# Where three sequences' last layers run: between the last sequence's steps instead of inside the perceptron stages

## The chip, the cores and the metric

The kernel runs on one core of a Trainium2 chip. The metric is the device time of one execution in microseconds (us), as the median of several runs. The profiler records one further execution; its span runs from the first to the last recorded event of the core.

## What is computed

Four sequences of 256 positions with 256 features pass through four layers. Layers 0, 2 and 3 are adapters (each sequence picks its expert's weights), layer 1 is attention with two perceptrons. All matmuls are done on values split in a high and a low part.

```python
def adapter(x, W_down, b_down, W_up, b_up, gamma, beta):      # layers 0, 2, 3
    h = gelu(x @ W_down[role] + b_down[role])                 # 256 -> 128
    y = x + h @ W_up[role] + b_up[role]                       # 128 -> 256
    mean, var = y.mean(-1), y.var(-1)
    return (y - mean) * rsqrt(var + 1e-5) * gamma[role] + beta[role]

def layer1(x):                                                # V = 256, H = 1024
    attn_out = softmax((x @ Wq) @ (x @ Wk).T / 16) @ (x @ Wv) @ Wp + bp
    cms_out = gelu(attn_out @ cW1 + cb1) @ cW2 + cb2 + one_hot(code)
    modifier = gelu(concat(attn_out, cms_out) @ mW1 + mb1) @ mW2 + mb2
    return clip(x + cms_out + modifier, 0, 1)

x = adapter(layer1(adapter(x, L0)), L2); out = adapter(x, L3)
```

## The kernel before

All data stays on the chip between loads and stores. A table, `SCHEDULE`, lists steps in one order; each engine's program goes through that list and emits its own instructions of each step, so an engine never overtakes in the list, and engines meet only through semaphores. The steps that matter here, with the sequence (or layer and sequence) as digits:

- `x`, `adp`, `mn`, `w`: a piece of 128x512 of input or weights lands in a raw buffer (SyncE or ScalarE issues the load) and is split: the high part by one engine, the low part by one. `SPLITS` names the two engines of each piece (A ScalarE, V VectorE, P GpSimd; GpSimd does both where nothing is named).
- `D.lb` (down), `U.lb` (up), `N.lb`, `T.lb`, `F.lb`: the adapter `l` of sequence `b`. `D` is 6 matmuls of TensorE, then two gelus on ScalarE (L603, L604) and the low part on VectorE (L772). `U` is 4 transposes that add the residual (L1007), 4 matmuls on the high part (L1012) and 2 on the low part (L1016); then VectorE takes the statistics (L784, L788, L790) and GpSimd the power -1/2 (L587). `RB` adds the up bias to the residual. For layers 0 and 2, `N` writes the normalized rows (L804) and `T` turns them (L1029, then ScalarE L655 and L659, VectorE L833 or L837) as the next layer's input. For layer 3, `F` normalizes and scales on VectorE (L916 twice, L922 twice), and the result leaves by two stores.
- `MN`, `Y`, `V`, `S`, `E`, `PT`, `A`: attention. `H1`/`CMS` and `H2A`/`H2B`/`MOD` are the two perceptrons, 8 hidden tiles each, for sequences 0 and 1 together at first (512 columns), then one by one (256 columns). `END` is the last two tiles of the last sequence, first output half 0 and then half 1. `Z.bk` adds up and clips the layer's output half `k` (VectorE L901, L905, L906, L909).
- `WARM.n` is `n` matmuls of 128x512 on a buffer of zeros; nothing uses their result.

Six PSUM banks go round as a ring; a step takes the bank that comes free first by the list. Layer 2's output goes to `xmid[:, b % 2]` (two slots) and its full value to `full[:, b % 2]`, so layer 3 of sequence `b` has to be done before layer 2 of sequence `b + 2` is turned. Likewise `gb`, the last layer's scale and shift, has two slots. Since sequences 0 and 1 share those slots with 2 and 3, `D.30 U.30 F.30` and `D.31 U.31 F.31` stand among the perceptron steps of sequence 2, `D.32` before `END.0`, and `U.32 F.32` after it.

Of the kernel before, what the change touches and what calls it, by code (L numbers as in the profile page):

```python
# [5 lines left out]
P = 128  # L6
F32 = mybir.dt.float32
# [11 lines left out]
E = 3  # L19
# [44 lines left out]
H2B.27 D.32 MOD.25 END.0 Z.30 END.1 Z.31 U.32 D.23 U.23 N.23 WARM.8 T.23 F.32 D.33 U.33 F.33
# [25 lines left out]
A RB.01 RB.02  # L90
V RB.21
# [20 lines left out]
EARLY = "x.0 x.1"  # L112
# [28 lines left out]
ROWS_OF = {word: line.split()[0] for line in ROWS_ON.splitlines() for word in line.split()[1:]}  # L141
BIAS_OF = {word: line.split()[0] for line in BIAS_ON.splitlines() for word in line.split()[1:]}


def build(nc, roles, codes, xs, weights, adapters0, adapters, expert_rows, vecs, out):
# [93 lines left out]
    adp_slot = {i: n % ADP_SLOTS for n, i in enumerate(adp_pieces)}  # L239
    adp_before = {i: (adp_pieces[n - ADP_SLOTS] if n >= ADP_SLOTS else None) for n, i in enumerate(adp_pieces)}  # L240

    with ExitStack() as ctx:
# [25 lines left out]
        full = sb("full", [P, 2, KF, S])  # L268
        gb = sb("gb", [P, 2, 2, V])
# [31 lines left out]
        def up(i, tt):  # L301
# [7 lines left out]
        s_gb = [sem(f"gamma_beta_landed{i}") for i in range(2)]  # L309
# [11 lines left out]
                "z_lo", "F", "N_rows", "centred", "T_full", "CE_res")}  # L321
# [32 lines left out]
        def freed(step):  # L354
# [40 lines left out]

        def split_target(piece, part):
# [3 lines left out]
            if kind == "adp":  # L400
                return adp[:, part, adp_slot[i], :]
# [22 lines left out]
        def layer_in(l, b, part):  # L424
# [3 lines left out]
            return (xmid if l == 3 else xin)[:, part, b % 2]  # L428
# [63 lines left out]
        def _(sp):  # L492
# [31 lines left out]
            for piece in mine:  # L524
# [29 lines left out]
        def _(pool):  # L554
# [7 lines left out]
            for kind, i in ORDER:  # L562
# [18 lines left out]
                elif kind == "U":  # L581

                    n = li[i[0]]
                    if nth("U", i) == 1:
# [3 lines left out]
                        .then_inc(pool_rstd, 1)  # L588

        @block.scalar  # L590
        def _(a):
# [14 lines left out]
            for kind, i in ORDER:  # L606
# [31 lines left out]
                elif kind == "T":  # L638
# [580 lines left out]
```

## Time and profile before

| | us |
|---|---|
| median of 3 runs (lowest, highest) | 196.51 (196.32, 196.68) |
| the profiled execution | 194.99 |
| its span | 193.2 |
| TensorE matmul busy | 180.1 (93%) |
| VectorE busy | 120.4 (62%) |
| ScalarE busy | 102.8 (53%) |
| GpSimd busy | 45.9 (24%) |

The profiled execution took 1.79 us more than its span, and is 1.52 us below the median of the runs. Durations below are of its span.

### The profile page before, as it was taken

How to read it: one execution, taken by the hardware profiler on the slowest of the kernel's cores; microseconds unless marked ns; L12 is line 12 of the kernel's file. 1: busy time of each engine (PE TensorE's matmuls, PEld its weight loads, DVE VectorE, ACT ScalarE, POOL GpSimd, SP SyncE). 2: the span in 40 equal slices, each digit the busy share in tenths (PEclk: the TensorE clock that was granted, in tenths of full speed). 3: DMA queues.
4: the chain of work that ended last, by engine and by line, in shares of the span. 5: the costliest groups of instructions: out<-in, count | busy, mean ns of one | idle time of the engine just before them, and what ended most of it. 6: DMA issues, size and time to landing. Idle time of an engine off the chain costs nothing.

```text
span 193.2 us, 3214 instructions
## 1 busy us (share of the span) xinstructions
PE 180.1 (93%) x1112; PEld 159.8 (83%) x1112; DVE 120.4 (62%) x299; ACT 102.8 (53%) x208; POOL 45.9 (24%) x61
## 2 busy tenths in 40 slices
PE   5868999999999999999999999999999999998780
PEld 4648999998888878898888888898999999996560
DVE  1469888899575353353642795545984267738585
ACT  4284869966967332629574326735763433671030
POOL 4481654525041000190300040201050003402201
PEclk9999999999999999999999999999999999999967
DMA  3887244144626211032000000000004001100011
GB/s 111 266 250 278 90 107 150 28 137 124 213 59 168 54 54 54 0 112 55 0 0 3 0 2 0 0 2 3 0 3 109 0 3 56 54 3 2 0 45 63
DMA packets 7824, 12.84 MB, mean 66 GB/s; under 512 B 1136, under 2 KB 2176, under 8 KB 7808
## 3 DMA queue, kind: packets, MB, share of 16 engines
q1 hardware_dynamic: 7520, 12.11, 20.9%
q10 hardware_dynamic: 288, 0.52, 0.9%
q8 instruction: 9, 0.15, 0.3%
q14 instruction: 7, 0.06, 0.1%
HBM read 11.59 MB, written 1.05 MB: 65 GB/s over the span
## 4 chain that ended last, share of the span: by engine, by line
PE 87%; DVE 6%; POOL 3%; issue 1%; ACT 1%; DVEq 0%; POOLq 0%; ACTq 0%
PE ring L938 51%; PE acc L1135 11%; PE acc L1158 11%; PE ring L953 3%; PE ring L1012 3%; PE ring L1007 3%; PE ring L1029 2%; PE ring L1016 1%; POOL res L579 1%; DVE bn L784 1%; POOL rstd L587 1%; PE ring L1072 1%; DVE yn L804 1%; DVE attn L753 1%; DVE w L753 0%
## 5 line engine op out<-in xcount | busy, mean ns | idle before, releaser
L938 PE MATMUL ring<-attn,w 128*128 128x512 f32 (+1 forms) x240 | 48.6, 348 | 0.0
L603 ACT ACTIVATE hidden<-ring,sv 128x512 fp32r<-128x512 f32 (+1 forms) x40 | 24.2, 605 | 44.8 <-PE ring L938 33.8
L938 PEld LDWEIGHTS ring<-attn,w 128*128 128x128 f32 x240 | 39.2, 189 | 5.6
L867 DVE TENSOR_TENSOR hidden<-ring,hidden 128x512 fp32r<-128x512 f32 (+1 forms) x40 | 23.1, 581 | 30.9 <-ACT ring L604 30.8
L938 PE MATMUL ring<-cms,w 128*128 128x256 f32 (+1 forms) x144 | 25.5, 320 | 0.0
L1158 PE MATMUL acc<-hidden,w 128*128 128x256 f32 (+1 forms) x132 | 24.1, 322 | 0.0
L1135 PE MATMUL acc<-hidden,w 128*128 128x512 f32 x96 | 23.2, 391 | 0.0
L604 ACT ACTIVATE ring<-ring,sv 128x512 f32<-128x512 f32 (+1 forms) x40 | 22.9, 572 | 0.0
L938 PEld LDWEIGHTS ring<-cms,w 128*128 128x128 f32 x144 | 20.9, 191 | 2.0 <-DVE cms L878 0.3
L1158 PEld LDWEIGHTS acc<-hidden,w 128*128 128x128 f32 x132 | 19.9, 190 | 2.1 <-issue 0.2
L1135 PEld LDWEIGHTS acc<-hidden,w 128*128 128x128 f32 x96 | 17.7, 188 | 3.5
L573 POOL TENSOR_TENSOR w<-raw,w 128x512 fp32r<-128x512 f32 x9 | 10.6, 1193 | 32.9 <-DVE w L749 29.9
L587 POOL TENSOR_TENSOR rstd<-veps,mhalf 128x2 f32<-128x2 f32 x12 | 8.8, 733 | 37.9 <-DVE veps L790 37.7
L579 POOL TENSOR_SCALAR res<-res,bcol 128x256 f32<-128x256 f32 x10 | 5.7, 582 | 46.8 <-DVE xin L909 44.1
L573 POOL TENSOR_TENSOR adp<-raw,adp 128x512 fp32r<-128x512 f32 x9 | 10.9, 1210 | 23.2 <-DVE adp L749 18.3
L655 ACT ACTIVATE xmid<-ring,raw 128x256 fp32r<-128x256 f32 x16 | 8.3, 562 | 10.2 <-PE ring L1029 9.9
L603 ACT ACTIVATE act_h<-ring,raw 128x256 fp32r<-128x256 f32 x12 | 5.7, 474 | 12.8 <-PE ring L938 12.8
L753 DVE TENSOR_TENSOR w<-raw,w 128x512 fp32r<-128x512 f32 x15 | 11.1, 750 | 1.9 <-POOL w L569 1.8
L953 PE MATMUL ring<-hidden 128*128 128x512 f32 x24 | 8.3, 505 | 2.0 <-POOL hidden L559 2.0
L784 DVE BATCH_NORM_STATS2 bn<-ring 128x6 f32<-128x256 f32 x24 | 9.1, 419 | 1.6 <-PE ring L1016 1.6
L804 DVE TENSOR_SCALAR yn<-ring,mv,rstd 128x256 f32<-128x256 f32 x16 | 7.9, 537 | 2.8 <-POOL rstd L587 2.8
L1012 PE MATMUL ring<-adp,act_h 128*128 128x256 f32 x48 | 9.1, 314 | 0.0
(103 smaller groups left out, 275.0 us busy)
## 6 DMA issues: line engine op xcount, KB each, us to landing
raw<-in_weights SPq DMA_DIRECT2D x24, 256.0 KB, 2.9
raw<-in_adapters SPq DMA_DIRECT2D x8, 256.0 KB, 2.7
raw<-in_adapters SPq DMA_DIRECT2D x4, 261.5 KB, 2.9
gb<-in_expert_rows SPq DMA_DIRECT2D x4, 256.0 KB, 3.5
out_x<-res SPq DMA_DIRECT2D x8, 128.0 KB, 1.8
res<-in_xs ACTq DMA_DIRECT2D x2, 256.0 KB, 2.8
res<-in_xs SPq DMA_DIRECT2D x2, 256.0 KB, 4.9
full<-in_expert_rows SPq DMA_DIRECT2D x4, 4.0 KB
```

The costliest lines, as they stand in the source:

```text
L573: pool.tensor_tensor(split_target(i, LO), source(i), split_target(i, HI).bitcast(F32), ALU.subtract).then_inc(lo_sem["P"], 1)
L587: pool.tensor_tensor(rstd[:, n, i[1], :], veps[:, n, i[1], :], mhalf[:, :], ALU.pow)\
L603: a.activation(hi, src, ACT.Gelu, bias=bias).then_inc(done, 1)
L604: a.activation(whole, src, ACT.Gelu, bias=bias).then_inc(done, 1)
L753: v.tensor_tensor(split_target(i, LO), source(i), split_target(i, HI).bitcast(F32), ALU.subtract).then_inc(lo_sem["V"], 1)
L784: v.bn_stats(bn[:, b, tt, :], up(i, tt)).then_inc(dve_link, 1)
L867: v.tensor_tensor(hidden[:, m % HID_SLOTS, LO, 0:w], ring[bank_of[("H1" if phase == 0 else "H2A", i, 0)]][:, 0:w], hidden[:, m % HID_SLOTS ...
L938: ins = t.matmul(out, l, r, start=(start and n == 0), stop=(stop and n == len(todo) - 1))
L953: t.matmul(ring[bank_of[(kind, i, 0)]][:, :], hidden[:, 0, HI, 0:P], hidden[:, 0, HI, :], start=True, stop=True)
L1012: t.matmul(up(i, tt), act_h[:, k % 2, HI, tt * P:(tt + 1) * P], adp[:, q, adp_slot[i], KF * P:KF * P + V], start=False, stop=False)
L1135: ins = t.matmul(acc[:, ft, cols(CHUNKS[c])], w2[:, p, ht, ft * P:(ft + 1) * P], hidden[:, m % HID_SLOTS, q, 0:w], start=(ht == 0 and n == 0),
L1158: ins = t.matmul(sums(g, ft), w4[:, p, ht, ft * P:(ft + 1) * P], hidden[:, m % HID_SLOTS, q, 0:w], start=(first and not (one_bank(g) and ft)),
```

## The change

Layer 2's turned output of sequences 0 and 1 goes to `vv[:, part, b]`, a buffer of attention that is free by then, and its full value stays in `res`; `full` is gone, and `gb` has four slots. Two adapter pieces may also go into the two halves of `mn`. So nothing forces layer 3 of the first sequences ahead of the later ones any more, and the whole table is written anew, with another assignment of the splits. Both tables below are cut to the lines that the text speaks of; `LAST_ON` is empty, so `F` stays on VectorE throughout.

```diff
 SCHEDULE = """
-WARM.12 x.0 x.1 BC.0 RB.00 adp.00 adp.01 D.00 mn.0 BC.1 U.00 N.00 adp.02 RB.01 BC.2 x.2 D.01 mn.1 mn.3 mn.2
+WARM.11 RB.00 mn.0 x.0 adp.00 BC.0 adp.01 D.00 BC.1 x.1 mn.1 U.00 RB.01 x.2 D.01 mn.2 N.00 U.01 mn.3 MN.0
...
-H2B.27 D.32 MOD.25 END.0 Z.30 END.1 Z.31 U.32 D.23 U.23 N.23 WARM.8 T.23 F.32 D.33 U.33 F.33
+Z.31 END.0 D.32 END.1 U.30 D.23 U.32 U.23 WARM.3 F.32 D.31 N.23 U.31 WARM.3 T.23 F.31 D.33 F.30 U.33 F.33
 SPLITS = """
-AP mn.0 adp.02 w.5 w.4 w.0 adp.03 w.11 adp.22
-AV x.0 adp.00 x.2 mn.1 w.9 w.3 w.8 adp.31
+AP x.2 mn.2 w.6 w.4 w.7 w.16 w.17 w.15 adp.33
+AV x.1 mn.3 adp.31
...
+VV mn.0 x.0 adp.00 adp.01 adp.02 x.3 w.5 adp.20 adp.30
 BIAS_ON = """
-A RB.01 RB.02
-V RB.21
+A RB.00 RB.01 RB.20
-EARLY = "x.0 x.1"
+EARLY = "mn.0 x.0"
...
-    adp_slot = {i: n % ADP_SLOTS for n, i in enumerate(adp_pieces)}
+    slot_user = [None] * ADP_SLOTS + [("Y", max(range(B), key=lambda b: nth("Y", b))),
+                                      ("V", max(range(B), key=lambda b: nth("V", b)))]
...
-        full = sb("full", [P, 2, KF, S])
-        gb = sb("gb", [P, 2, 2, V])
+        gb = sb("gb", [P, B, 2, V])
...
-            return (xmid if l == 3 else xin)[:, part, b % 2]
+            if l == 3:
+                return turned_rows(2, b, part)
+            return xin[:, part, b % 2]
+
+        def turned_rows(l, b, part):
+
+            return vv[:, part, b] if l == 2 and b < 2 else xmid[:, part, b % 2]
...
             def gamma_beta(b):
-                if b >= 2:
-                    sp.wait_ge(dve["F"], 2 * nth("F", (3, b - 2)))
+                sp.wait_ge(pe["BC"], nth("BC", b))
...
                     if l == 2 and b < 2:
-                        a.wait_ge(pe["BC"], B)
-                        a.wait_ge(pe["S"], nth("S", b + 2))
-                        a.wait_ge(pe["V"], nth("V", b + 2))
+                        a.wait_ge(pe["A"], max(nth("A", c) for c in range(B) if nth("V", c) % 2 == b))
                     if l == 2 and b >= 2:
-                        a.wait_ge(pe["U"], nth("U", (3, b - 2)))
+                        a.wait_ge(pe["S"], nth("S", b))
+                        a.wait_ge(pe["V"], nth("V", b))
```

TensorE around the end of the perceptrons, before: D.32, the last MOD, END.0 and END.1 in one row, U.32, D.23, and the first rows of U.23.

```order
L938 MATMUL ring1<-xmid,adp 128x256 x6
L1158 MATMUL acc<-hidden,w4 128x256 x6
L1120 MATMUL acc<-hidden,w4 128x256 x12
L1007 MATMUL ring2<-ident,full 128x128 x4
L1012 MATMUL ring2<-adp,act_h 128x256 x4
L1016 MATMUL ring2<-adp,act_h 128x256 x2
L938 MATMUL ring5<-xin,adp 128x256 x6
L1007 MATMUL ring4<-ident,res 128x128 x2
```

And now: D.30 (from `vv`), the last MOD, END.0, D.32, END.1, U.30, D.23, and the first row of U.32.

```order
L987 MATMUL ring2<-vv,adp 128x256 x6
L1207 MATMUL acc<-hidden,w4 128x256 x6
L1169 MATMUL acc<-hidden,w4 128x256 x6
L987 MATMUL ring0<-xmid,adp 128x256 x6
L1169 MATMUL acc<-hidden,w4 128x256 x6
L1056 MATMUL ring3<-ident,res 128x128 x4
L1061 MATMUL ring3<-adp,act_h 128x256 x4
L1065 MATMUL ring3<-adp,act_h 128x256 x2
L987 MATMUL ring4<-xin,adp 128x256 x6
L1056 MATMUL ring5<-ident,res 128x128 x4
```

Behind END.0 there is now also D.32 and U.30 and, further down, D.31 and U.31 (D.30 stands one step ahead of END.0); ahead of it stood D.30, U.30, D.31, U.31 and D.32 before.

VectorE behind the last Z, before: statistics of U.32, the low part of D.23, statistics of U.23, the rows N.23, T.23 and F.32.

```order
L784 BN_STATS bn<-ring2 128x6 x2
L788 BN_AGGR mv<-bn 128x2 x2
L790 TENSOR_SCALAR veps<-mv 128x2
L772 TENSOR_TENSOR act_h<-ring5,act_h 128x256
L784 BN_STATS bn<-ring4 128x6
L784 BN_STATS bn<-ring3 128x6
L788 BN_AGGR mv<-bn 128x2 x2
L790 TENSOR_SCALAR veps<-mv 128x2
L804 TENSOR_SCALAR yn<-ring4,mv,rstd 128x256
```

And now, the stretch from the statistics of U.23 on: F.32, the low part of D.31, N.23, and the first row of U.31's statistics. Ahead of it stand the low part of D.32, the statistics of U.30, the low part of D.23 and the statistics of U.32.

```order
L830 BN_STATS bn<-ring1 128x6
L830 BN_STATS bn<-ring2 128x6
L834 BN_AGGR mv<-bn 128x2 x2
L836 TENSOR_SCALAR veps<-mv 128x2
L965 SCALAR_TENSOR_TENSOR res<-ring5,mv,gb 128x256 x2
L971 SCALAR_TENSOR_TENSOR res<-res,rstd,gb 128x256 x2
L818 TENSOR_TENSOR act_h<-ring4,act_h 128x256
L850 TENSOR_SCALAR yn<-ring1,mv,rstd 128x256
L850 TENSOR_SCALAR yn<-ring2,mv,rstd 128x256
L830 BN_STATS bn<-ring0 128x6 x2
```

N.23, on which T.23, D.33 and U.33 hang, now has a whole F and more ahead of it on VectorE.

VectorE at the start, before: the low parts of both x, BC.0, adp.00's low part, adp.01's high part, and D.00's low part.

```order
L753 TENSOR_TENSOR xin<-res,xin 128x512 x2
L764 COPY bcol<-ring1 128x8
L768 TENSOR_TENSOR bsum<-bcol,raw 128x2
L753 TENSOR_TENSOR adp<-raw,adp 128x512
L749 TENSOR_SCALAR adp<-raw 128x512
L772 TENSOR_TENSOR act_h<-ring2,act_h 128x256
```

And now: both parts of mn.0, x.0, adp.00 and adp.01, with BC.0 ahead of the last.

```order
L795 TENSOR_SCALAR w4<-raw 128x512
L799 TENSOR_TENSOR w4<-raw,w4 128x512
L795 TENSOR_SCALAR xin<-res 128x512
L799 TENSOR_TENSOR xin<-res,xin 128x512
L795 TENSOR_SCALAR adp<-raw 128x512
L799 TENSOR_TENSOR adp<-raw,adp 128x512
L810 COPY bcol<-ring1 128x8
L814 TENSOR_TENSOR bsum<-bcol,raw 128x2
L795 TENSOR_SCALAR adp<-raw 128x512
L799 TENSOR_TENSOR adp<-raw,adp 128x512
L818 TENSOR_TENSOR act_h<-ring2,act_h 128x256
```

The first sequence's splits moved to VectorE alone, and x.1 left the head of the queue.

## Rows read from the trace of the kernel before

**Rows 1.** Busy time by stretch: PE, PEld, DVE, ACT, POOL, clock, DMA share, GB/s.
```profile
15.60:43.40 27.80, 27.58 (x220) 26.43 (x221) 24.74 (x60) 22.11 (x47) 11.79 (x13) 1.00 0.41 120
174.40:193.20 18.80, 11.13 (x60) 8.78 (x59) 13.06 (x39) 2.75 (x6) 3.00 (x5) 0.85 0.09 28
```

**Rows 2.** Waits of PE from 40 to 160 us: waited for, total us, times, longest.
```profile
PE ring L938 <- DVE probT L841: 0.2, 1, 0.2
```

**Rows 3.** Chain that ended last, in order of time: start, us, what.
```profile
21.73 1.44 PE ring L938 x12
...
28.10 0.93 PE ring L953 x4
...
42.42 0.44 PE ring L1007 x4
42.85 0.48 PE ring L1012 x4
43.33 0.24 PE ring L1016 x2
```

**Rows 4.** Timeline of the start: start us, us, engine, what, [idle before, releaser].
```profile
1.99 5.19 PE L953 MATMUL ring<-hidden 128*128 128x512 f32 x12 [1.99 <-POOL hidden L559]
...
6.36 0.63 ACT L611 ACTIVATE adp<-raw 128x512 fp32r<-128x512 f32 x1 [2.32 <-DMA raw<-in_adapters]
...
7.71 0.68 DVE L753 TENSOR_TENSOR adp<-raw,adp 128x512 fp32r<-128x512 f32 x1
...
10.07 0.42 DVE L772 TENSOR_TENSOR act_h<-ring,act_h 128x256 fp32r<-128x256 f32 x1 [1.34 <-ACT ring L604]
...
11.09 0.76 DVE L784 BATCH_NORM_STATS2 bn<-ring 128x6 f32<-128x256 f32 x2 [0.33 <-PE ring L1016]
...
13.23 1.00 DVE L804 TENSOR_SCALAR yn<-ring,mv,rstd 128x256 f32<-128x256 f32 x2 [0.89 <-POOL rstd L587]
14.14 0.15 DVE L764 COPY bcol<-ring 128x8 f32<-128x8 f32 x1
...
14.41 1.14 DVE L753 TENSOR_TENSOR attn<-res,attn 128x512 fp32r<-128x512 f32 x1
...
15.60 0.51 PE L938 MATMUL ring<-attn,adp 128*128 128x256 f32 x2 [0.63 <-DVE attn L753]
```

**Rows 5.** Timeline from 160 us: F of an earlier sequence, then the tail.
```profile
160.85 0.87 DVE L916 SCALAR_TENSOR_TENSOR res<-ring,mv,gb 128x256 f32<-128x256 f32 x2
...
161.82 0.88 DVE L922 SCALAR_TENSOR_TENSOR res<-res,rstd,gb 128x256 f32<-128x256 f32 x2
...
162.62 0.42 DVE L867 TENSOR_TENSOR hidden<-ring,hidden 128x256 fp32r<-128x256 f32 x1
...
162.95 0.41 DVE L772 TENSOR_TENSOR act_h<-ring,act_h 128x256 fp32r<-128x256 f32 x1
...
174.42 0.42 DVE L901 TENSOR_TENSOR res<-acc,res 128x256 f32<-128x256 f32 x1 [0.15 <-PE acc L1120]
...
175.75 0.42 DVE L901 TENSOR_TENSOR res<-acc,res 128x256 f32<-128x256 f32 x1
...
177.64 0.47 ACT L603 ACTIVATE act_h<-ring,raw 128x256 fp32r<-128x256 f32 x1 [3.82 <-PE ring L938]
...
178.48 0.42 DVE L772 TENSOR_TENSOR act_h<-ring,act_h 128x256 fp32r<-128x256 f32 x1 [0.17 <-ACT ring L604]
...
183.32 1.07 DVE L823 TENSOR_SCALAR full<-ring,raw,bsum 128x256 f32<-128x256 f32 x2 [0.61 <-PE ring L1029]
...
185.29 0.87 DVE L916 SCALAR_TENSOR_TENSOR res<-ring,mv,gb 128x256 f32<-128x256 f32 x2
...
187.97 0.76 DVE L784 BATCH_NORM_STATS2 bn<-ring 128x6 f32<-128x256 f32 x2 [0.50 <-PE ring L1016]
...
189.13 0.87 DVE L916 SCALAR_TENSOR_TENSOR res<-ring,mv,gb 128x256 f32<-128x256 f32 x2
...
190.10 0.88 DVE L922 SCALAR_TENSOR_TENSOR res<-res,rstd,gb 128x256 f32<-128x256 f32 x2
```

More of the change, by code:

```diff
@@ L238, in build @@
     adp_pieces = [i for k, i in PIECES if k == "adp"]
-    adp_slot = {i: n % ADP_SLOTS for n, i in enumerate(adp_pieces)}
-    adp_before = {i: (adp_pieces[n - ADP_SLOTS] if n >= ADP_SLOTS else None) for n, i in enumerate(adp_pieces)}
+    slot_user = [None] * ADP_SLOTS + [("Y", max(range(B), key=lambda b: nth("Y", b))),
+                                      ("V", max(range(B), key=lambda b: nth("V", b)))]
+    adp_slot, adp_before = {}, {}
+    for i in adp_pieces:
+        k = min(range(len(slot_user)), key=lambda m: where[slot_user[m]] if slot_user[m] else m - RING)
+        adp_slot[i], adp_before[i] = k, slot_user[k]
+        assert slot_user[k] is None or where[slot_user[k]] < where[("W", ("adp", i))]
+        slot_user[k] = ("U", i)
     with ExitStack() as ctx:
@@ L308, in build @@
         s_x = [sem(f"x_landed{b}") for b in range(B)]
[L309 removed]
+        s_gb = [sem(f"gamma_beta_landed{i}") for i in range(B)]
         s_out = sem("out_landed")
@@ L337, in build @@
                     mine[(i, tt)] = len(mine) + 1
+        n_last = {"A": {}, "V": {}}
+        for kind, i in ORDER:
+            if kind == "F":
+                mine = n_last[last_on(i[1])]
+                mine[i[1]] = TT * (len(mine) + 1)
         n_full = {"A": {}, "V": {}}
@@ L394, in landed, with adapter @@
             return {"res": s_x, "raw": s_raw}[at][n], landing[piece]
+        def adapter(i, part):
+            k = adp_slot[i]
+            return adp[:, part, k, :] if k < ADP_SLOTS else mn[:, part, k - ADP_SLOTS].rearrange("p a b -> p (a b)")
         def split_target(piece, part):
@@ L400, in split_target @@
             if kind == "adp":
-                return adp[:, part, adp_slot[i], :]
+                return adapter(i, part)
             if kind == "mn":
@@ L538, in _ @@
                         .then_inc(s_code, 16)
-                if piece == ("w", 16):
-                    gamma_beta(0)
-                    gamma_beta(1)
+                if piece == ("w", 19):
+                    for b in range(B):
+                        gamma_beta(b)
             for kind, i in ORDER:
@@ L588, in _ @@
                         .then_inc(pool_rstd, 1)
+                elif kind == "F" and last_on(i[1]) == "A":
+                    b = i[1]
+                    pool.wait_ge(s_gb[b], 16)
+                    for tt in range(TT):
+                        pool.wait_ge(act["F"], n_last["A"][b] - (TT - 1 - tt))
+                        pool.tensor_tensor(res[:, b, tt, :], res[:, b, tt, :], gb[:, b, 0, :], ALU.mult)\
+                            .then_inc(pool_gamma, 1)
+                    for tt in range(TT):
+                        pool.wait_ge(pool_gamma, n_last["A"][b] - (TT - 1 - tt))
+                        pool.tensor_tensor(res[:, b, tt, :], res[:, b, tt, :], gb[:, b, 1, :], ALU.add)\
+                            .then_inc(pool_f, 1)
         @block.scalar
@@ L658, in _ @@
                         bias = bsum[:, b, kf:kf + 1] if l == 2 else ev(b, BETA[l] + kf)
-                        a.activation((full[:, b % 2] if l == 2 else res[:, b])[:, kf, :], turned(i, kf),
-                                     ACT.Identity, scale=ev(b, GAMMA[l] + kf), bias=bias).then_inc(act["T"], 1)
+                        a.activation(res[:, b, kf, :], turned(i, kf), ACT.Identity, scale=ev(b, GAMMA[l] + kf), bias=bias).then_inc(act["T"], 1)
+                elif kind == "F" and last_on(i[1]) == "A":
+                    l, b = i
+                    a.wait_ge(dve["F_nmr"], n_last["A"][b] // TT)
+                    for tt in range(TT):
+                        a.activation(res[:, b, tt, :], up(i, tt), ACT.Identity, scale=rstd[:, li[l], b, tt:tt + 1],
+                                     bias=nmr[:, li[l], b, tt:tt + 1]).then_inc(act["F"], 1)
                 elif kind in ("MN", "Y", "V", "PT"):
@@ L1012, in _ @@
                             t.matmul(up(i, tt), act_h[:, k % 2, HI, tt * P:(tt + 1) * P],
-                                     adp[:, q, adp_slot[i], KF * P:KF * P + V], start=False, stop=False)
+                                     adapter(i, q)[:, KF * P:KF * P + V], start=False, stop=False)
                     t.wait_ge(dve["D"], k)
```

92 lines of the change are left out of this document (49 added, 43 removed).

## The prediction

> **What bounds the kernel now.** First the busy time by stretch [rows 1]. From 15.6 to 43.4 us TensorE is busy 27.6 of 27.8 us, and VectorE, which feeds it, 24.7: both are nearly full. From 40 to 160 us TensorE waited once, for 0.2 us [rows 2], so in the middle every matmul taken out is time saved and nothing that VectorE does there costs anything. In the last 18.8 us TensorE is busy 11.1 us and VectorE 13.1 [rows 1]: there the chain U, statistics, N, T, D, U, F of the last sequence decides, and both engines wait in turn. So there are three parts: a start until TensorE's work is continuous, a body as long as its matmuls, a tail as long as a chain. I take the end of END.0 as the border of body and tail, since Z.30 starts at once behind it, at 174.42 [rows 5].
>
> In the start, the first matmul is at 1.99 us and the last wait of some size ends at 15.60 [rows 4]. Between them TensorE has only D and U of sequence 0, D of 1, a third of D.02 and 12 idle matmuls. It waits for splits: VectorE's low part of x.2 took 1.14 us where the same form took 0.68 [rows 4], with GpSimd splitting beside it.
>
> **Part 1: the body gets shorter.** Prices of TensorE's steps are read from the chain: 12 matmuls of 256 columns are 1.44 us, so D with 6 is 0.72; U is 0.44 + 0.48 + 0.24 = 1.16; the 4 idle matmuls are 0.93 [rows 3]. Ahead of END.0's end stood D.30, U.30, D.31, U.31 and D.32; now only D.30 does. That takes away 2 D and 2 U, 1.44 + 2.32 = **3.8 us** (3.76). Their VectorE work leaves the body too, which saves nothing there. Both F also leave it; the last layer's eight stores and four loads of scale and shift (each load now queued behind piece w.19 and ahead of five adapter pieces on SyncE) lie beside 80 us of matmuls or behind results that are ready, and cost nothing. Were an adapter piece late by it, TensorE would wait for it in D; adp.23 has the least room, and it is needed only behind group 2's first MOD.
>
> **Part 2: the start.** I follow the new order with the old durations. adp.00 was there at 6.36 [rows 4], and being third in the queues again it should be now. VectorE has split x.0 by then, and does adp.00 in 0.45 + 0.60, to about 7.5; before, it ended the low part at 8.39, since BC.0 came first [rows 4]. D.00 is then done at about 8.1. ScalarE now adds the bias ahead of the gelus, from BC.0's end at 7.8, in about the time of two gelus (2 times 0.47, to 8.7), and VectorE starts D.00's low part 0.84 behind the first gelu's start [rows 5], at about 9.5, 0.6 earlier than the 10.07 of before; the statistics can start 1.02 behind that as they did (10.07 to 11.09), at 10.5, but VectorE has x.1's low part and mn.1's high part first, and gets to them at 11.1. That is no gain. The gain is in what comes next: x.1 is split in time for D.01 to be done at 11.1, its gelus end at 13.0 and VectorE does its low part ahead of N.00, so U.01 ends at about 13.75. Before, at that time U.01, D.02 and x.2's low part were still to come. From 13.75 on TensorE has, up to the first H1, 13 groups of 12 matmuls in attention (18.7 us), D.02 and D.03 (1.4), U.02 (1.2), five transposing steps of 0.44 (2.2) and two small BC (some 0.4): 23.9 us in all, which ends at 37.7. I find waits by VectorE's order: MN.1 for mn.3's low part (0.35), S.1 for Y.1's low part, because statistics of U.02, the maximum of S.0 and N.02 stand ahead of it (0.45), and 0.15 more: 38.6.
>
> VectorE is full in this walk, so each lengthened copy counts. The trace has such an excess of 0.46 at 14.41 [rows 4]; I allow nearly three of them, 1.3 us, since this start has more of GpSimd's and VectorE's splits side by side, and get H1.00 at 39.9. Before, H1.00 began at 43.33 + 0.24 = 43.57 with U.03 (1.16) done, which now comes later, so the like point is 42.4 [rows 3]. Gain **2.5 us**, with bounds of 0 (the trace shows a start whose every microsecond went to waits of this kind) and 3.8 (no excess copies). WARM.4's 0.93 is in it, since the new table has none there.
>
> The page "SBUF — State Buffer" of the Trainium skill, section "SBUF: two separate sides", says that VectorE and GpSimd hold one port pair in turn, whole instructions long, when VectorE reads two SBUF inputs, and this table gives VectorE more such splits. By that rule the low parts of raw pieces are what gets longer, and the row of 1.14 against 0.68 is such a case [rows 4]; the allowance would then be near its upper end.
>
> **Part 3: the tail.** Now VectorE's order decides. With Z.30's start as zero, and steps from start to start: a Z is 175.75 - 174.42 = 1.33; the low part of a D is 0.33 (162.62 to 162.95); a U's statistics 1.16 (187.97 to 189.13); F 0.97 + 0.80 = 1.77 (160.85, 161.82, 162.62); N 0.91 (13.23 to 14.14); T.23 with its two low parts 1.97 (183.32 to 185.29) [rows 4, 5].
> - Z.30 to 1.33. END.1 is now D.32 later, so Z.31 can start at 1.44, just behind Z.30: to 2.8. D.32's low part to 3.1, statistics of U.30 to 4.3.
> - D.23's gelu began 1.89 behind Z.31's start and VectorE's low part 0.84 behind that [rows 5]: 4.2 to 4.3, so hardly a wait. Low part to 4.6, statistics of U.32 to 5.8, of U.23 to 6.9. Until here it is the old chain, and TensorE keeps up (U.23 done at 5.7).
> - F.32 to 8.7, D.31's low part to 9.0, N.23 to 9.9, statistics of U.31 to 11.1. T.23's matmuls (0.5 to 1.1 us, at either clock) lie beside these, so T.23 goes to 13.1.
> - F.31 to 14.8, D.33's low part to 15.2 (its matmuls and gelus lie beside F.31), F.30 to 16.9 (U.33 beside it). From U.33's statistics to the end of F.33 it takes what it took, 190.98 - 187.97 = 3.0: **19.9**.
> Before it was 190.98 - 174.42 = 16.6 [rows 5]. The tail grows by **3.4 us** (19.93 - 16.56 = 3.37). All three F and all three U of VectorE come to be on the path, where before only TensorE's part was. Below: if TensorE's clock falls, as it did at the end of before (0.85 over the tail [rows 1]), it costs nothing while VectorE is the bound, and up to 0.5 us at T.23 if not. I bound this term by 3.0 (one low part lies in a wait) and 4.4 (that clock, and half a us of queueing ahead of N.23).
>
> **Sum.** -3.8 - 2.5 + 3.4 = -2.9. Against its own time the profiled execution would take 194.99 - 2.9 = 192.1 (span 190.3); the measured median stands 1.52 above that execution, and the same offset gives 196.51 - 2.9 = **193.6 us**, 1.5% less.
>
> **Rivals.**
> 1. *The start gives little.* VectorE was busy 24.7 of 27.8 us already [rows 1], and my walk assumes that it never lags; if it lags so that the gain is 1.0 (WARM.4 and little else), the time is 193.6 + 1.5 = 195.1. For it: almost the same splits and low parts have to be done, on the same engine. Against: between 7.2 and 15.6 TensorE had D, U, D and a third of D to do, 2.8 us, and the rest was waits that another order can fill.
> 2. *The start gets longer, and the whole is slower.* Ten operations of VectorE between 9.5 and 38 us read two SBUF inputs beside a splitting GpSimd. If each is lengthened as the one at 14.41, by 0.46, that is 4.6 us, 3.3 more than allowed: 193.6 + 3.3 = 196.9, slower by 0.2%. The gain is gone when the excess is 2.9 us above the allowance. The one row of that length among many normal ones speaks against it.
> 3. *The tail is not paid in full.* If U.30 and F.30 fit where I see VectorE full, the tail grows by 2 us only: 192.2. Against it stand the sums above, which have no gap left for VectorE.
> 4. *Waits in the body.* The new order puts T.23's chain and END closer, and moves CE and Z. I went through the places where a gelu or a Z is followed closely and found each covered (before END.0, the low part of the last hidden tile is 0.1 us early). If 1.5 us of waits turn up there, the time is 195.1.
> 5. *The clock.* Eleven idle matmuls instead of twelve, and three and three instead of eight at the end. The first twelve took 5.19 us for 12 times 0.23 at the higher level [rows 3, 4], so all ran at the lower one, 1.2 GHz, and D.00 followed at the higher. If eleven do not raise it, D.00 to U.01 run slower, at most their 3.8 us of matmuls again, most of it inside waits: +1 us, 194.6.
>
> The Trainium skill, "TensorE: Matmul & The Clock Gate", section "What's actually happening", has the clock low by default and raised by activity; by it, fewer idle matmuls risk a lower clock in the tail, where this trace shows 0.85 with eight of them [rows 1]. The sum would be the same by both while VectorE bounds the tail.
>
> **How the numbers follow.** Forecast 0.47 (192.8 to 194.5). Rival 1 0.18, rival 4 0.10, rival 5 0.05, all still faster, at 194.6 to 195.1; rival 3 0.08; rival 2 and its like 0.12. The range that leaves out 2 in 10 goes from 192.2 to 195.9. A measurement of this kernel can tell 0.2% (0.4 us) from no change. Faster by more: 0.47 + 0.08 and most of 0.33, so 0.83; within it 0.06; slower 0.11.
>
> **What would show it.** END.0 should end about 6.3 us earlier, at 168.1, and the first H1 begin at 39.9. In the tail VectorE should be busy almost without gaps for 20 us, with N.23 starting 9.0 behind Z.30 (before: 7.3). Wrong would be: a VectorE with waits over 0.5 us in the tail, TensorE waits over 0.3 us between 40 and 168 us, an H1.00 after 42 us, or copies of 1.1 us in a row on VectorE in the start.

## The result, and the profile after

The changed kernel takes **191.5 us** (median of 4 runs, 191.4 to 191.59), beside 196.41 for the kernel before in the same comparison: ratio 0.972, 95% interval 0.967 to 0.977. The forecast was 193.6 with a range from 192.2 to 195.9. The direction was right, the size was not: 4.9 us were gained where 2.9 were forecast, and the time lies below the range.

The executions of the kernel before fall in three separate groups by the clock that TensorE was granted, so that a difference of medians and a difference of two profiles are not the same here; this turned out to be most of what was missing.

The profiled execution after took 191.44 us, its span 189.7 (193.2 before): the profiles differ by 3.5 us, not by 4.9. Busy time after, from the page:

```profile
PE 177.0 (93%) x1105; PEld 157.3 (83%) x1105; DVE 122.2 (64%) x298; ACT 101.9 (54%) x206; POOL 50.6 (27%) x64
```

By stretch, as in [rows 1]: the start from 13.75 on, where the forecast had U.01 end (its last matmuls are at 13.63 to 14.1), then the body and the tail.

```profile
13.75:40.00 26.25, 25.63 (x206) 24.55 (x207) 23.98 (x59) 18.34 (x40) 14.93 (x18) 1.00 0.38 121
40.00:168.00 128.00, 128.00 (x772) 114.39 (x771) 71.63 (x160) 72.76 (x144) 27.69 (x29) 1.00 0.13 42
168.00:190.00 22.00, 12.75 (x87) 10.59 (x85) 18.40 (x58) 4.38 (x10) 4.39 (x7) 0.87 0.15 49
```

TensorE is busy in all of the 128 us of the body, where before it had one wait of 0.2 [rows 2]. In the tail it is busy 12.75 of 22 us, and VectorE 18.40: VectorE bounds it, as forecast.

The chain that ended last gives the borders. U.03 stands behind the first H1 tiles now (49.46 to 50.61), and END.0 is the row of L1169 at 166.81. The chain lets a group begin some 0.16 behind the timeline's start of it, so H1.00, at 39.73 in the timeline below, is 39.90 on the chain's scale, on which it was 43.57 before:

```profile
34.62 10.75 PE ring L987 x66
45.37 1.36 PE acc L1184 x6
...
49.46 0.44 PE ring L1056 x4
49.90 0.47 PE ring L1061 x4
50.37 0.24 PE ring L1065 x2
...
166.09 0.72 PE acc L1207 x6
166.81 0.72 PE acc L1169 x6
167.53 0.72 PE ring L987 x6
168.25 0.73 PE acc L1169 x6
169.01 0.43 DVE res L945
```

The timeline has the first H1 (the 512-column row) at 39.73, and the tail from Z.30 on to the last operation:

```profile
39.73 1.56 PE L987 MATMUL ring<-attn,w 128*128 128x512 f32 x6
...
167.57 0.42 DVE L945 TENSOR_TENSOR res<-acc,res 128x256 f32<-128x256 f32 x1 [0.16 <-PE acc L1169]
...
174.46 0.87 DVE L965 SCALAR_TENSOR_TENSOR res<-ring,mv,gb 128x256 f32<-128x256 f32 x2
...
176.22 0.42 DVE L818 TENSOR_TENSOR act_h<-ring,act_h 128x256 fp32r<-128x256 f32 x1
176.56 0.99 DVE L850 TENSOR_SCALAR yn<-ring,mv,rstd 128x256 f32<-128x256 f32 x2
...
184.41 0.76 DVE L830 BATCH_NORM_STATS2 bn<-ring 128x6 f32<-128x256 f32 x2
...
186.54 0.88 DVE L971 SCALAR_TENSOR_TENSOR res<-res,rstd,gb 128x256 f32<-128x256 f32 x2
```

No row of VectorE between 168 and 187 us names a wait. N.23 (L850) starts 8.99 behind Z.30 (forecast 9.0), and the tail is 187.42 - 167.57 = 19.85 long (forecast 19.93, before 16.56).

| step | forecast | from the two profiles |
|---|---|---|
| start | -2.5 | H1.00 at 39.90 on the chain (39.9 forecast; like point of before 42.4): -2.5 |
| body | -3.8 | 167.53 - 39.90 - 1.16 (U.03) = 126.5, before 174.40 - 43.57 = 130.8: -4.4 |
| tail | +3.4 | 19.85 against 16.56: +3.3 |
| span | -2.9 | -3.5 |
| from profile to median | 0 | -1.4 |

The last line: the median of before stands 1.42 above its profiled execution, that of after 0.06.

### The profile page after: what moved, and what is told of

Same layout as the page of the kernel before. It is cut to its first block, busy times and chain, and to the rows that moved or that the text cites. A ratio compares the mean times of both kernels' runs of the same rounds, so it can differ in the third digit from the quotient of the medians.

```text
span 189.7 us, 3199 instructions
## 1 busy us (share of the span) xinstructions
PE 177.0 (93%) x1105; PEld 157.3 (83%) x1105; DVE 122.2 (64%) x298; ACT 101.9 (54%) x206; POOL 50.6 (27%) x64
## 4 chain that ended last, share of the span: by engine, by line
PE 77%; DVE 13%; ACT 3%; issue 2%; DMA 1%; SPq 1%; DVEq 0%; ACTq 0%
PE ring L987 49%; PE acc L1184 12%; PE acc L1207 11%; DVE bn L830 2%; DVE res L965 2%; DVE res L971 2%; DMA raw<-in_adapters 1%; SPq L559 1%; PE ring L1061 1%; PE ring L1078 1%; PE ring L1056 1%; ACT res L658 1%; DVE yn L850 1%; DVE act_h L818 1%; DVE mv L834 1%
## 5 line engine op out<-in xcount | busy, mean ns | idle before, releaser
L604 POOL TENSOR_TENSOR w<-raw,w 128x512 fp32r<-128x512 f32 x17 | 21.2, 1252 | 46.3 <-DVE w L795 26.7
L604 POOL TENSOR_TENSOR adp<-raw,adp 128x512 fp32r<-128x512 f32 x5 | 6.0, 1208 | 30.9 <-DVE adp L795 27.3
L610 POOL TENSOR_SCALAR res<-res,bcol 128x256 f32<-128x256 f32 x10 | 5.0, 508 | 32.0 <-DVE xin L953 29.9
L850 DVE TENSOR_SCALAR yn<-ring,mv,rstd 128x256 f32<-128x256 f32 x16 | 7.9, 538 | 2.2 <-POOL rstd L618 2.2
L1002 PE MATMUL ring<-hidden 128*128 128x512 f32 x17 | 6.8, 554 | 2.0 <-POOL hidden L590 2.0
L696 ACT ACTIVATE xmid<-ring,raw 128x256 fp32r<-128x256 f32 x12 | 6.2, 563 | 4.3 <-PE ring L1078 4.0
L1056 PE MATMUL ring<-ident,res 128*128 128x128 f32 x48 | 7.3, 275 | 0.8 <-ACT res L658 0.8
L1061 PE MATMUL ring<-adp,act_h 128*128 128x256 f32 x40 | 7.2, 302 | 0.4 <-ACT act_h L645 0.2
```

The lines of the kernel that those rows point to most:

```text
L604: pool.tensor_tensor(split_target(i, LO), source(i), split_target(i, HI).bitcast(F32), ALU.subtract).then_inc(lo_sem["P"], 1)
L850: v.tensor_scalar(yn[:, k % 2, tt, :], up(i, tt), mv[:, n, b, tt, 0:1], rstd[:, n, b, tt:tt + 1], ALU.subtract, ALU.mult).then_inc(dve["N_ ...
L1056: t.matmul(up(i, tt)[:, kf * P:(kf + 1) * P], res[:, b, kf, tt * P:(tt + 1) * P], ident[:, :], is_transpose=True, start=(kf == 0 and (tt = ...
L1061: t.matmul(up(i, tt), act_h[:, k % 2, HI, tt * P:(tt + 1) * P], adapter(i, q)[:, KF * P:KF * P + V], start=False, stop=False)
```

## The experiments

Every run stood beside runs of the kernel before on the same chip. Ratios are to those.

**1. The kernel before, once more.** No edit.

> The kernel before, unchanged, run again. Of the 4.9 us by which the medians fell, the profiles show only 3.5 (spans 193.2 and 189.7); the profiled execution of before was 1.4 us under its median. Theory A: executions of before fall in two groups, near 195.0 and near 196.5, because TensorE's clock stays at the lower level for longer in some of them; then the runs at 196.5 have a lower mean clock than the 0.985 of the profiled one, and a profile of such a run shows the extra 1.5 us in the tail or in the start. Theory B (rival): the offset is the same for all, something outside the span; then clock and span of the runs do not differ between the groups.

Measured: 196.24 us (12 executions), ratio 0.9992 (0.9944 to 1.004). Put together with the executions of before that stood beside all experiments, 74 in all, they form three groups and nothing between them: 13 at 194.8 to 195.3 with a mean clock of 0.985 to 0.994; 32 at 196.1 to 196.6 with 0.970 to 0.979; 29 at 197.4 to 198.2 with 0.963 to 0.968. The profile of before (194.99) is one of the first group, as is this run's (195.2); the median is one of the second. Span and clock differ between the groups, so the offset is not the same for all, as Theory B had it. The ten executions of the changed kernel lie in one group, 191.4 to 191.7.

**2. The new buffers with the old tables.** After, with `SCHEDULE`, `SPLITS` and `BIAS_ON` of before, and:

```diff
-EARLY = "mn.0 x.0"
+EARLY = "x.0 x.1"
```

> The changed kernel's buffers (vv and res for layer 2's output, four slots for scale and shift, the two halves of mn for adapters) with the tables of before. Theory of three parts: nothing of the gain is in the buffers, ratio 1.000 within 0.003 (196.4 or so). Rival: the waits that the buffers take away were hidden costs, then 0.5 us or more faster.

Measured: 195.97 (194.48 to 197.71), ratio 0.996 (0.9913 to 1.0006), in three groups again. The medians mix the groups, and by them the buffers give nothing that is clear of noise. Group by group they do give something: 2 executions at 194.5 to 194.8, 5 at 195.8 to 196.1 and 5 at 197.3 to 197.7, each group 0.4 to 0.5 below its like of before, and the middle ones (5 and 32 executions) do not overlap. So the main gain is not in the buffers, but some 0.4 us is, and the traces show where. Before, adp.33's high part on VectorE waited for an adapter slot until U.22's last matmul had read it, and U.22's statistics stood behind that split, 0.45 us behind U.22's end:

```profile
164.28 0.43 DVE L749 TENSOR_SCALAR adp<-raw 128x512 fp32r<-128x512 f32 x1 [0.91 <-PE ring L1016]
164.62 0.75 DVE L784 BATCH_NORM_STATS2 bn<-ring 128x6 f32<-128x256 f32 x2
```

With the two more slots of this run the split waits for nothing, and the statistics begin 0.04 us behind U.22's end. T.22 and the MOD behind it then take 0.44 and 0.72 on the chain, where before they took 0.66 and 0.93:

```profile
165.79 0.42 DVE L796 TENSOR_SCALAR adp<-raw 128x512 fp32r<-128x512 f32 x1
166.71 0.76 DVE L831 BATCH_NORM_STATS2 bn<-ring 128x6 f32<-128x256 f32 x2 [0.50 <-PE ring L1066]
```

```profile
170.26 0.44 PE ring L1079 x4
170.70 0.72 PE acc L1208 x6
```

The profile of this run fell in the slowest group (197.26 us), and shows where that group loses its time: H1.00 begins at 45.89, 2.5 us behind the profile of before. Rows by stretch, the clock third from the end:

```profile
12.00:15.00 3.00, 1.17 (x7) 0.79 (x6) 2.00 (x9) 1.90 (x5) 2.28 (x3) 0.84 0.82 271
15.00:18.00 3.00, 2.66 (x12) 2.37 (x12) 2.97 (x6) 1.32 (x4) 0.26 (x1) 0.50 0.63 231
18.00:20.00 2.00, 2.00 (x11) 2.00 (x11) 1.85 (x7) 0.31 (x1) 0.00 (x0) 0.50 1.00 274
20.00:22.00 2.00, 2.00 (x16) 2.00 (x15) 0.22 (x2) 0.79 (x2) 0.69 (x1) 0.79 0.33 119
```

TensorE was busy 1.17 of 3 us between 12 and 15, waiting for the splits of x.2 and adp.02, and behind this gap it ran at the lower level, 1.2 GHz, in the middle of the densest part of the start. The profile of before has the same gap, without the fall, and that of after has no such gap:

```profile
12.00:15.00 3.00, 1.13 (x6) 0.59 (x4) 2.04 (x8) 1.66 (x4) 2.52 (x3) 1.00 0.81 239
```

```profile
12.00:15.00 3.00, 2.69 (x19) 2.25 (x20) 2.38 (x8) 2.19 (x5) 2.83 (x4) 1.00 0.99 345
```

**3. The third layers moved, old tables otherwise.** The new buffers, as in run 2. The six steps leave the body; the tail is that of after.

```diff
-... CE.1 D.30 H2B.10 H2B.11 adp.23 H2B.12 U.30 T.21
-H2A.20 MOD.10 F.30 H2B.13 H2A.15 MOD.11 adp.32 D.31 ...
+... D.30 MOD.25 Z.30 Z.31 END.0
+D.32 END.1 U.30 D.23 U.32 U.23 WARM.3 F.32 D.31 N.23 U.31 WARM.3 T.23 F.31 D.33 F.30 U.33 F.33
```

> Tables of before, only D, U and F of layer 3 of sequences 0 and 1 taken out of the body and the tail's order that of the changed kernel. Prediction's terms: body 3.8 us shorter, tail 3.4 us longer, so 0.4 us faster (196.0); if the body's 4.4 us of the two traces belongs to the move, 1.1 us faster (195.3). Rival: the move is the main gain, 2 us or more, and the new start gives the rest.

Measured: 196.39 (195.79 to 197.79), ratio 1.0011 (0.997 to 1.0053). Against run 2, which has the same buffers, its groups stand 0.1 higher: 7 executions at 195.8 to 196.6 (mean 196.01, run 2's middle group 195.87) and 5 at 197.4 to 197.8 (197.59 against 197.51). The move by itself brings nothing that can be told from zero. Its profile too has the clock at 0.62 from 15 to 18 us and 0.71 from 18 to 20.

**4. The new start, the third layers left in the body.** After, with `D.30` behind CE.1's work and the other five spread as before, and the tail of before.

```diff
-... H2A.10 H2A.20 H2B.10 H2B.11 RB.22 H2B.12 H2B.13 MOD.10 H2A.16
+... H2A.10 D.30 H2A.20 H2B.10 H2B.11 H2B.12 U.30 H2B.13 MOD.10 F.30 H2A.16
```

> The changed kernel with layer 3 of sequences 0 and 1 put back among the perceptron steps of sequence 2 and the tail's order of before; new start, new splits, new order of the rest. Theory: it keeps the start's gain of 2.5 us and loses only 0.4 to 1.1 us against the changed kernel, so 2.5 to 3.5 us faster than before (193.0 to 193.9). Rival (the move is the main gain): under 1.5 us faster than before.

Measured: 196.83 (195.38 to 197.05), ratio 0.9993 (0.9958 to 1.0029), so slower than after by 5. The start was the new one, at full clock in the profile, yet the executions form two groups, 4 at 195.4 to 195.6 and 8 at 196.8 to 197.1. Up to H2A.10 its table is that of after, which has one group, so the cause is likely behind that; but the profile is of the faster group, and no trace shows what the slower one loses, some 1.4 us. What the faster one loses is in the body:

```profile
134.10 1.65 DVE L929 SCALAR_TENSOR_TENSOR res<-acc,rbias,res 128x256 f32<-128x256 f32 x4
...
135.66 0.68 DVE L799 TENSOR_TENSOR mn<-raw,mn 128x512 fp32r<-128x512 f32 x1
...
136.26 0.42 DVE L818 TENSOR_TENSOR act_h<-ring,act_h 128x256 fp32r<-128x256 f32 x1
136.73 0.78 PEld L987 LDWEIGHTS ring<-attn,w 128*128 128x128 f32 x6 [2.46 <-DVE act_h L818]
136.73 0.98 PE L987 MATMUL ring<-attn,w 128*128 128x256 f32 x6 [2.25 <-DVE act_h L818]
```

D.30's low part (136.26) stood behind eight operations of CE.1 and a split on VectorE, and TensorE waited 2.25 us for it. That is my placing of D.30, not a price of the third layers, so this run does not weigh the move; run 7 does it again.

**5. Eight idle matmuls in the gap of before.**

```diff
-... RB.01 BC.2 x.2 D.01 mn.1 mn.3 mn.2
+... RB.01 BC.2 x.2 D.01 WARM.8 mn.1 mn.3 mn.2
```

> The kernel before with eight more idle matmuls of 128x512 behind D.01, where TensorE waited from about 12.2 to 14.5 us. 47 executions of before fell in three groups, 194.8 to 195.2 at a mean clock of 0.985 to 0.994, 196.1 to 196.6 at 0.970 to 0.979, 197.6 to 198.1 at 0.963. Clock theory: the groups are executions in which the clock falls in or behind the gaps of TensorE between 12 and 15.6 us, as in the two slow-group profiles of the variants; with the gap filled all runs lie in the first group, near 195.0, and none at 196.4 or above. Rival (the groups come from elsewhere): three groups as before, median 196.4.

Measured: 194.52 (194.13 to 195.17; 11 executions in one group, clock 0.980 to 0.993), ratio 0.9912 (0.9876 to 0.9948), beside 196.34 for before with all three groups. Work that nobody uses makes the kernel 1.8 us faster. The profile shows TensorE's gap filled and the clock at full level to 22 us:

```profile
12.00:15.00 3.00, 2.86 (x16) 2.19 (x14) 2.13 (x7) 1.96 (x5) 2.91 (x3) 1.00 1.02 347
15.00:18.00 3.00, 3.00 (x27) 3.00 (x27) 2.97 (x8) 1.74 (x5) 0.18 (x1) 1.00 0.65 228
```

The eleven stand 0.5 below the first group of before in the mean (194.59 against 195.09; the profiles differ by 0.8, spans 192.4 and 193.2), and in the profile x.2's low part took 0.68 instead of 1.14. The rest of the 1.8, more than 1 us, is the groups.

**6. Runs 3 and 5 together.** The table of run 3 with `WARM.8` behind `D.01`.

> Tables of before with only layer 3 of sequences 0 and 1 moved to the tail, and the same eight idle matmuls. Against the run of before with the same filler this gives the move by itself, without the clock's groups. By the trace of the changed kernel the tail costs 3.3 us, and the body gets 3.8 (four steps' matmuls) to 4.4 us shorter: 0.5 to 1.1 us faster than the filled before, so 194.0 to 194.5. Rival (the move is the main gain): 2 us or more, 193.0 or less.

Measured: 194.4 (193.88 to 194.78), ratio 0.9913 (0.9881 to 0.9946). The clock's part is gone from this run and from run 5, and it is 0.1 us the faster (194.4 against 194.52). But run 5 has the old buffers and this one the new, which give some 0.4 (run 2). So the move itself costs some 0.2 to 0.3 us here, which is within the spread of the executions, with one wait of 0.5 us on CMS in the body and a start that was 0.8 longer in this profile.

**7. Run 4 with better places.** `D.30` behind H2B.13, `U.30` behind H2A.16, `F.30` behind H2B.14, `D.31` behind MOD.12, `U.31` and `F.31` as in run 4, tail of before.

```diff
-... H2B.12 H2B.13 MOD.10 H2A.16 T.21 H2A.23 H2B.14 MOD.11 MOD.12 H2A.21
+... H2B.12 H2B.13 D.30 MOD.10 H2A.16 U.30 T.21 H2A.23 H2B.14 F.30 MOD.11 MOD.12 D.31 H2A.21
```

> The changed kernel with D, U and F of layer 3 of sequences 0 and 1 among the perceptron steps, some steps later than in the first attempt, where D.30's low part lay behind the 3.3 us of VectorE that end the first perceptron and TensorE waited 2.3 us. Theory: start and its clock are those of the changed kernel, the move back costs 0.5 to 1.1 us, so 192.0 to 192.6 in one group, plus any wait of the new places. Rival (the move is the main gain): 193.5 or more without a wait over 0.5 us in the body.

Measured: 194.02 (193.87 to 194.72, one group), ratio 0.9907 (0.9873 to 0.9941). H1.00 is at 39.96, the tail 16.6 long as before. After gains 2.5 us on it. Its body (39.96 to 173.46) is 133.5 us, where after's (39.73 to 167.57), with the 3.76 us of the moved steps added, would be 131.6. The 1.9 us between them are waits that this placing makes: U.30 waits for D.30's low part, and D.31's low part stands behind F.30 on VectorE, with TensorE waiting for both. Its start is 0.2 longer. What is left for the move itself is some 0.4 us, an estimate: 3.76 less in the body, 3.3 more in the tail.

**8. Two F off VectorE.**

```diff
 LAST_ON = """
+A F.30 F.31
 """
```

> The changed kernel with F.30 and F.31 on ScalarE (normalizing) and GpSimd (scale and shift) instead of VectorE. If VectorE's order is what sets the tail, as the walk has it, 3.5 us leave it; then the chain over D.33, its gelus and U.33 takes over, 1.8 us earlier than now: 189.7. Rival (the tail is bound by the last sequence's chain anyway): 191.4, no change. A second rival: GpSimd's power -1/2 of U.33 queues behind its own work on F.30, then 191 to 192.

Measured: 192.77 (192.67 to 193.12), ratio 0.984 (0.9809 to 0.9871), slower than after by 1.3. GpSimd takes 1.41 us for each of an F's two steps, and U.33's power -1/2 stands behind them:

```profile
184.31 1.41 POOL L626 TENSOR_TENSOR res<-res,gb 128x256 f32<-128x256 f32 x2
...
185.68 1.41 POOL L630 TENSOR_TENSOR res<-res,gb 128x256 f32<-128x256 f32 x2
187.04 0.71 POOL L619 TENSOR_TENSOR rstd<-veps,mhalf 128x2 f32<-128x2 f32 x1
187.78 0.88 DVE L972 SCALAR_TENSOR_TENSOR res<-res,rstd,gb 128x256 f32<-128x256 f32 x2 [1.94 <-POOL rstd L619]
```

**9. The changed kernel, once more.** No edit.

> The changed kernel once more, beside the next three on one chip. If its freedom from the clock's groups is its own and not luck of four executions, all of its executions lie within 0.5 us of 191.5, at a mean clock of 0.98 to 0.99, while those of the kernel before spread over 195 to 198. If it was luck, some execution of it stands 1.2 to 2.7 us above the others at a clock of 0.97 or less.

Measured: 191.5 (191.46 to 191.66, 6 executions), ratio 0.9757 (0.9722 to 0.9791); before beside it had 195.03 to 198.16. All ten of its executions so far lie in one group, so this was not the luck of four.

**10. F.30 off VectorE, early in the tail.**

```diff
-... U.23 WARM.3 F.32 D.31 N.23 U.31 WARM.3 T.23 F.31 D.33 F.30 U.33 F.33
+... U.23 WARM.3 F.32 F.30 D.31 N.23 U.31 WARM.3 T.23 F.31 D.33 U.33 F.33
 LAST_ON = """
+A F.30
 """
```

> The changed kernel, with F.30's row work on ScalarE and its scale and shift on GpSimd, and F.30 right behind F.32 in the list, where ScalarE and GpSimd have nothing that a later step of the last sequence waits for. If VectorE is what bounds the tail, F.30's 1.77 us leave it, and D.33's gelus and U.33 bound instead after 1.06 us of that: about 190.4 in place of 191.5. If what bounds the tail is the chain through GpSimd and ScalarE of the last sequence, it gives nothing, or costs 1 us as F.30 and F.31 did when they stood late.

Measured: 193.41 (193.16 to 193.7), ratio 0.9851 (0.9816 to 0.9886): slower than after by 1.9, where 1.1 faster was expected. F.30's rows (ACT L706) wait until VectorE has ended F.32 and written their factors (L961), and D.31's gelu stands behind them:

```profile
176.28 0.15 DVE L961 SCALAR_TENSOR_TENSOR nmr<-mv,rstd 128x2 f32<-128x2 f32 x1
176.46 1.02 ACT L706 ACTIVATE res<-ring,nmr,rstd 128x256 f32<-128x256 f32 x2 [4.69 <-DVE nmr L961]
...
177.38 0.47 ACT L646 ACTIVATE act_h<-ring,raw 128x256 fp32r<-128x256 f32 x1
...
178.22 0.42 DVE L819 TENSOR_TENSOR act_h<-ring,act_h 128x256 fp32r<-128x256 f32 x1 [1.79 <-ACT ring L647]
...
178.56 0.99 DVE L851 TENSOR_SCALAR yn<-ring,mv,rstd 128x256 f32<-128x256 f32 x2
```

In after the same gelu began at 174.61. N.23 starts 2.0 later (178.56 against 176.56), which is the loss. The expectation had overlooked that D.31's gelu is a later step on ScalarE.

**11. F.32 and F.30 off VectorE, each behind the gelu.**

```diff
-... U.23 WARM.3 F.32 D.31 N.23 U.31 WARM.3 T.23 F.31 D.33 F.30 U.33 F.33
+... U.23 WARM.3 D.31 F.32 N.23 U.31 WARM.3 T.23 F.30 F.31 D.33 U.33 F.33
 LAST_ON = """
+A F.30 F.32
 """
```

> As the run before, but F.32 and F.30 both off VectorE, with F.32 behind D.31 and F.30 just ahead of F.31. N.23 then has only D.31's low part ahead of it and comes up to 1.77 us earlier, as far as T.23 and TensorE follow: 189.7 if VectorE is the bound until U.33; if GpSimd's powers -1/2 queue behind its 2.8 us for each F, the chain loses about 1 us of that and it comes to 190.7 or more.

Measured: **190.97** (190.86 to 191.97), ratio 0.9738 (0.9698 to 0.9777), 0.5 less than after beside it: the fastest version here (five executions at 190.9 to 191.0, one at 191.97). N.23 starts at 175.81, 0.75 earlier; up to 1.77 was expected. What it gains there is partly lost behind it:

```profile
180.91 1.59 POOL L626 TENSOR_TENSOR res<-res,gb 128x256 f32<-128x256 f32 x2 [0.65 <-ACT res L706]
181.06 1.73 DVE L972 SCALAR_TENSOR_TENSOR res<-res,rstd,gb 128x256 f32<-128x256 f32 x2
...
182.71 0.41 DVE L819 TENSOR_TENSOR act_h<-ring,act_h 128x256 fp32r<-128x256 f32 x1
183.18 0.50 PEld L1066 LDWEIGHTS ring<-adp,act_h 128*128 128x128 f32 x2 [0.61 <-DVE act_h L819]
```

VectorE's two steps of F.31 took 1.73 us beside GpSimd's F.30 where they take 0.88 alone, and D.33's low part stands behind them; TensorE's clock is 0.50 from 182 to 185 us besides. By the Trainium skill, "SBUF — State Buffer", section "SBUF: two separate sides", VectorE with two SBUF inputs and GpSimd lock one shared port pair against each other; this row agrees.

**12. The new order with the old engines for the first splits.**

```diff
-WARM.11 RB.00 mn.0 x.0 adp.00 BC.0 adp.01 D.00
+WARM.11 mn.0 x.0 adp.00 BC.0 RB.00 adp.01 D.00
 SPLITS = """
-VV mn.0 x.0 adp.00 adp.01 ...
+AP mn.0
+AV x.0 adp.00
+VP adp.01
```

> The changed kernel with the first pieces split by two engines as before: mn.0 on ScalarE and GpSimd, x.0 and adp.00 on ScalarE and VectorE, adp.01 on GpSimd and VectorE (the bias RB.00 stands behind BC.0 for it). If the start's gain comes from the order of steps, with D.01 and U.01 ahead of D.02, H1.00 starts within 0.7 us of 39.9 and the time is at most 192.2, all executions in one group. If it comes from VectorE splitting the first sequence's pieces alone, H1.00 is at 41 or later and the time at 193 or more, and TensorE's gaps ahead of 15 us come back, and the clock's groups with them.

Measured: 191.74 (191.58 to 192.32, one group), ratio 0.9773 (0.9736 to 0.9809). H1.00 is at 39.90, 0.17 behind after. So the engines of these splits are worth 0.2 us, and the start's gain lies in the rest of the new start. That is above all the order, D.01 and U.01 ahead of D.02, but also the engines of the other splits and the absence of WARM.4 (0.93 us [rows 3]); these were not taken apart.

## Why the prediction was wrong, and where it was right

**From profile to median: wrong, and the cause of the miss.** The step that failed is "the measured median stands 1.52 above that execution, and the same offset gives" 193.6. It took the offset for a fixed cost outside the profile. It was none: the profiled execution of before was of the fastest group, and its median of the next one, 1.2 us slower in the mean. The new start removes the gap ahead of 15 us, its executions have no such groups (the result and run 9), and the offset goes with it. With an offset of 0.06 the prediction's own 192.1 would have been 192.2, 0.7 from the measured time instead of 2.1. Run 5 shows it: filling the gap alone, in the kernel before, leaves one group. Where the slower groups lose their time is read from the profiles of runs 2 and 3, which have the start of before; of before itself no slower execution was profiled. The numbers at hand could have warned: 1.52 is much against three runs that agree within 0.4.

**Body: the moved steps right, 0.6 missing.** The 3.76 us of D and U are gone, as the counts of matmuls between the borders have it (four D and four U after, six and five before, U.03 now among them). Of the rest, 0.43 has a place, and it is not the move but the adapter slots, to which the prediction gave nothing. The chain of before has T.22 and the MOD behind it at 0.66 and 0.93, where they take 0.44 and 0.72 elsewhere:

```profile
167.76 0.66 PE ring L1029 x4
168.42 0.93 PE acc L1158 x6
```

T.22 began as soon as the first half of N.22 was there and waited 0.2 us for the second, and the MOD's first weights came 0.2 us late behind it. Such waits lie within records that look busy: a list of TensorE's waits, as [rows 2], names none from 160 to 174 us. Run 2 has the old tables and the new slots, and there both are gone: its body is 0.4 shorter than that of before. The other 0.2 stays open.

**Start: right in sum, not in every term.** H1.00 came where it was forecast, and run 12 shows that the engines of the first splits are not the cause. But the 1.3 us allowed for lengthened copies of VectorE did not turn up as such: every low part of 512 columns that it made between 14 and 39 us took 0.68 or 0.69. Longer were three small operations beside a split of GpSimd: L836 at 12.18 (0.39) and at 15.46 (0.48), and L892 at 37.10 (0.85). Each takes 0.17 elsewhere, so that is 1.2 us of excess in all. One low part took 1.76, just before H1.00 began:

```profile
37.10 0.85 DVE L892 TENSOR_SCALAR nmax<-smax 128x2 f32<-128x2 f32 x1
...
39.48 1.76 DVE L799 TENSOR_TENSOR w<-raw,w 128x512 fp32r<-128x512 f32 x1
```

Whether these lay on TensorE's path is not shown. The sum hit its size by terms that are not those of the forecast, which is luck in part. TensorE's records fill 25.63 of 26.25 us, where the walk had 23.9 of matmuls. Which short waits make up the difference was not settled. Rival 2, which was these copies in number, did not come: one such row, not ten.

**Tail: right.** 19.85 against 19.93, by VectorE's sum alone. Run 10 shows the same from outside: 2.0 us more ahead of N.23 cost 1.9. But the last sequence's own chain is close behind VectorE's sum: run 11 took 3.5 us of F off VectorE and gained 0.5. The clock of 0.87 in the tail cost nothing there, as forecast, since VectorE's row names no wait.

**The move as a whole.** Forecast: -3.8 + 3.4 = -0.4. Measured: a cost of 0.1 to 0.3, within the spread, with the old tables (run 3 against 2, run 6 against 5 less the buffers), some 0.4 gained with the new (run 7, less its waits). The third layers' place is nearly even. The 4.9 us of the change are its start, 2.5 in the profiles and 1.4 by the clock, then 0.4 by the adapter slots, 0.4 to 0.5 by the move and 0.2 that stays open in the body.

**Rival 5 (the clock)** looked at the right thing with the wrong sign: it asked whether eleven idle matmuls raise the clock, not whether before lost it. The Trainium skill, "TensorE: Matmul & The Clock Gate", section "What's actually happening", calls the clock's rise at the start of a kernel variable from run to run and counts its penalty under 1% of a typical span. The groups here vary from run to run too, but by a fall of the clock behind a sparse stretch, and the slowest is 1.4% above the fastest (197.9 against 195.1).

## What to carry to other kernels

Compare the profiled execution with the median before using either: when they differ by more than the runs spread, list the executions with their granted clocks, since a change may remove a group and not only a duration. A gap of TensorE right ahead of its densest stretch deserves filling, with useful work first and idle matmuls otherwise. Compare such a kernel with its variants group by group, since medians hid the 0.4 us of run 2. Before a step is put on another engine, look at what stands behind it in that engine's queue: F.30 ahead of D.31's gelu lost 1.9 us, F.32 and F.30 behind it gained 0.5.

## What the runs showed of the hardware

- One program on one core ran at three speeds, 195.1, 196.3 and 197.9 us, with TensorE at 0.986, 0.972 and 0.963 of full speed on average; in a profile of the slowest group (of run 2, the same start), the lower level held from 15 to 20 us, behind a stretch with 1.17 of 3 us busy.
- Eight unused 128x512 matmuls in that stretch took the groups away and made the kernel 1.8 us faster (run 5). Run 4 has two groups 1.4 us apart though the start's gap is gone; the cause is open.
- GpSimd takes 1.41 us for a pair of 128x256 multiplications or additions on SBUF, and 1.59 while VectorE reads two SBUF inputs; VectorE's own pair of that size (multiply and add in one) takes 0.88, and 1.73 in that case (run 11).
